# Modulation products inside the last output chunk, and attention outputs turned through the turned-score banks

## What was changed

In attention, both turned output halves go into the next place of the `ps_t` ring instead of a `ps_s` slot (half 0) or `ps_o` (half 1). ScalarE copies them from there back into `osb`, and VectorE divides out of `osb`. The places of the ring are counted by a list of uses. In the tail, the sums are turned ahead of the first output tile of the last chunk, into `ps_t`; the four `h @ A` products stand behind that tile, and the other three tiles follow them. Tanh writes `m32` at a place of its own, no longer over `b_raw`, and so no longer waits for the copies of `b`. VectorE makes the modulation before the last three additions. In the MLP's lead-in the copy of `b`'s first columns comes ahead of the `wdown` cast.

```diff
@@ attention
+        uses = [("rows", 0)] + [(0, s, e) for s in range(LAG) for e in range(MAPS)]
+        for g in range(GROUPS):
+            for k in range(NS):
+                at = g * NS + k + LAG
+                step = [divmod(at, NS) + (e,) for e in range(MAPS)] if at < GROUPS * NS else []
+                uses += step[:MAPS // 2] + [("out", g - 1, 1)] * (g > 0 and k == 0) + step[MAPS // 2:]
+                uses += [("rows", g + 1)] * (k == ROWS_STEP and g + 1 < GROUPS) + [("out", g, 0)] * (k == OUT0_STEP)
+        number = {use: n for n, use in enumerate(uses + [("out", GROUPS - 1, 1)])}
...
             def turn_out(g, c):
                 pe.wait_ge(out_read, 2 * g + c + 1)
-                bank = ps_o[:] if c else ps_s[:, free_slot()]
+                n = out_no(g, c)
+                pe.wait_ge(exped, n - BANKS + 1)
                 for q in range(HALF // P):
-                    mm = nc.tensor.transpose(bank[:, q * P:(q + 1) * P], osb[:, c, q * P:(q + 1) * P], ident[:])
-                mm.then_inc(outs_turned if c else filled, 1)
+                    mm = nc.tensor.transpose(ps_t[:, n % BANKS, q * P:(q + 1) * P], osb[:, c, q * P:(q + 1) * P], ident[:])
+                mm.then_inc(scored_t, 1)
@@ pv, before the first sums of a half
-                if s == FIRST_SUM[0] and g:
-                    pe.wait_ge(outs_divided, g)
-                if s == FIRST_SUM[1]:
-                    pe.wait_ge(out_read, 2 * g + 1)
+                if s in FIRST_SUM and (g or s):
+                    pe.wait_ge(out_read, 2 * g + FIRST_SUM.index(s))
@@ ScalarE
             def read_out(g, c):
                 act.wait_ge(summed, NS * g + LAST_SUM[c] + 1)
+                if g:
+                    act.wait_ge(scaled, 2 * (g - 1) + c + 1)
                 nc.scalar.copy(osb[:, c], ps_o[:]).then_inc(out_read, 1)
+
+            def read_turned(g, c):
+                n = out_no(g, c)
+                act.wait_ge(scored_t, n + 1)
+                nc.scalar.copy(osb[:, c], ps_t[:, n % BANKS]).then_inc(exped, 1)
...
-                        exp(*step)
+                        exp(*step, range(MAPS // 2))
+                    if g and k == 0:
+                        read_turned(g - 1, 1)
+                    if step:
+                        exp(*step, range(MAPS // 2, MAPS))
                     if k == ROWS_STEP and g + 1 < GROUPS:
                         read_rows(g + 1)
+                    if k == OUT0_STEP:
+                        read_turned(g, 0)
             read_out(GROUPS - 1, 1)
+            read_turned(GROUPS - 1, 1)
@@ VectorE
             def reciprocals(g, c):
-                if c:
-                    dve.wait_ge(outs_turned, g + 1)
-                bank = ps_o[:] if c else ps_s[:, next_bank()]
-                nc.vector.reciprocal(rec[:, c], turned(bank)[:, :, D0]).then_inc(rec_done, 1)
-                return bank
+                dve.wait_ge(exped, out_no(g, c) + 1)
+                nc.vector.reciprocal(rec[:, c], turned(c)[:, :, D0]).then_inc(rec_done, 1)
@@ divide
-                nc.vector.tensor_tensor(cols(part), turned(bank)[:, :, 0:D0], over, ALU.mult).then_inc(scaled, 1)
+                nc.vector.tensor_tensor(cols(part), turned(c)[:, :, 0:D0], over, ALU.mult).then_inc(scaled, 1)
                 dve.wait_ge(scaled, 2 * g + c + 1)
-                dve.sem_inc(outs_divided if c else freed, 1)
@@ tail, TensorE
             def turn_sums():
                 pe.wait_ge(sum_ready, 4)
-                pe.wait_ge(y_added, NCH * TT)
                 for t in range(TOK // P):
-                    mm = nc.tensor.transpose(ps_y[0:RR, t // TT, t % TT * P:(t % TT + 1) * P],
+                    mm = nc.tensor.transpose(ps_t[0:RR, t // TT, t % TT * P:(t % TT + 1) * P],
...
                 for t in range(TT):
                     n = c * TT + t
+                    if n == (NCH - 1) * TT:
+                        turn_sums()
+                    if n == (NCH - 1) * TT + 1:
+                        pe.wait_ge(a_ready, 4)
+                        pe.wait_ge(h_loaded, 32)
+                        pe.wait_ge(tanh_ready, 1)
+                        for h in range(NCH):
+                            ha(h)
...
-            pe.wait_ge(a_ready, 4)
-            pe.wait_ge(h_loaded, 32)
-            ha(0)
-            turn_sums()
-            for c in range(1, NCH):
-                ha(c)
@@ tail, ScalarE
             nc.scalar.copy(b_hi[:], b_raw[:]).then_inc(bh_ready, 1)
+            act.wait_ge(sum_turned, 1)
+            nc.scalar.activation(m32[:], ps_t[0:RR].rearrange("p c n -> p (c n)"), ACT.Tanh).then_inc(tanh_ready, 1)
             act.wait_ge(in_loaded, 32)
             act.wait_ge(heads_sum, 1)
             nc.scalar.copy(win[:, 0, HI], raw_in[:]).then_inc(raw_hi, 1)
-            act.wait_ge(sum_turned, 1)
-            act.wait_ge(b_placed, 64)
-            nc.scalar.activation(m32[:], ps_y[0:RR].rearrange("p c n -> p (c n)"), ACT.Tanh).then_inc(tanh_ready, 1)
@@ tail, VectorE
-            add(3)
+            add(3, range(1))
             dve.wait_ge(raw_hi, 1)
...
+            add(3, range(1, TT))
             dve.wait_ge(mod_ready, NCH)
@@ MLP, ScalarE's split_hi
+                if lead:
+                    nc.scalar.copy(bgrp[:, slot], f32(bst[:, bass.ds(g * FG, FG)])).then_inc(b_copied, 1)
                 act.wait_ge(raw_loaded, 48 * g + 16)
...
-                nc.scalar.copy(bgrp[:, slot], f32(bst[:, bass.ds(g * FG, FG)])).then_inc(b_copied, 1)
+                if not lead:
+                    nc.scalar.copy(bgrp[:, slot], f32(bst[:, bass.ds(g * FG, FG)])).then_inc(b_copied, 1)
@@ places
-        m32 = place("mod32", [RR, TOK], rows_at + 16 * kib)
+        m32 = place("mod32", [RR, TOK], parts_at)
```

More of the change, by code:

```diff
@@ L918, in attention_block @@
         scored_t = sem("scored_t")
-        outs_turned = sem("outs_turned")
-        outs_divided = sem("outs_divided")
         exped = sem("exped")
@@ L956, in maps_of, with out_no @@
             return PAIRS * first, PAIRS * first + 1
+        uses = [("rows", 0)] + [(0, s, e) for s in range(LAG) for e in range(MAPS)]
[6 more added lines that the diff above has]
+        number = {use: n for n, use in enumerate(uses + [("out", GROUPS - 1, 1)])}
         def turned_no(g, s, e):
-            rows = min(g + 1 + (s > ROWS_STEP + LAG), GROUPS)
-            return UNITS_T * g + MAPS * s + e + rows
+            return number[g, s, e]
         def rows_no(g):
-            return turned_no(g - 1, ROWS_STEP + LAG, MAPS - 1) + 1 if g else 0
+            return number["rows", g]
+        def out_no(g, c):
+            return number["out", g, c]
         def beside_second(g, s):
@@ L1246, in _, with exp @@
         def _(act):
-            def exp(g, s):
-                if NS * g + s >= PROBS:
+            def exp(g, s, some=range(MAPS)):
+                if some[0] == 0 and NS * g + s >= PROBS:
                     g0, t = (g, s - PROBS) if s >= PROBS else (g - 1, s - PROBS + NS)
                     act.wait_ge(summed, NS * g0 + LAST_READ[t] + 1)
-                for e in range(MAPS):
+                for e in some:
                     n = turned_no(g, s, e)
@@ L1341, in low_tops, with turned @@
                 nc.vector.tensor_tensor(ntop[:, 1], least[:, g % 2], f32(ntop[:, 0]), ALU.subtract).then_inc(tops_split, 1)
-            def turned(bank):
-                return bank.rearrange("p (q e) -> p q e", e=32)
+            def turned(c):
+                return osb[:, c].rearrange("p (q e) -> p q e", e=32)
             def cols(t):
@@ L1349, in reciprocals, with divide @@
             def reciprocals(g, c):
-                if c:
-                    dve.wait_ge(outs_turned, g + 1)
-                bank = ps_o[:] if c else ps_s[:, next_bank()]
-                nc.vector.reciprocal(rec[:, c], turned(bank)[:, :, D0]).then_inc(rec_done, 1)
-                return bank
-            def divide(g, c, bank):
+                dve.wait_ge(exped, out_no(g, c) + 1)
+                nc.vector.reciprocal(rec[:, c], turned(c)[:, :, D0]).then_inc(rec_done, 1)
+            def divide(g, c):
                 differential = layer_of(g).differential
@@ L1381, in body @@
                         if g and k == 0 and n == PER_STEP - 1:
-                            divide(g - 1, 1, reciprocals(g - 1, 1))
+                            reciprocals(g - 1, 1)
+                            divide(g - 1, 1)
                             difference(g - 1, 1)
@@ L1388, in body @@
                         count = entry
-                        bank = reciprocals(g, 0)
+                        reciprocals(g, 0)
                         if g + 1 < GROUPS:
                             least_of_parts(g + 1, count)
-                        divide(g, 0, bank)
+                        divide(g, 0)
                         if g + 1 < GROUPS:
@@ L1409, in _ @@
                 body(g)
-            divide(GROUPS - 1, 1, reciprocals(GROUPS - 1, 1))
+            reciprocals(GROUPS - 1, 1)
+            divide(GROUPS - 1, 1)
```

(4 more changed lines are left out.)

## The computation

```python
xn = _layernorm(x)
# layer 0: differential attention, 32 heads of 16, 8 key heads, rope
aw = softmax(s1) - lam_full * softmax(s2)
attn0 = (aw @ v) * (1.0 - LAMBDA_INIT) @ wo.T
# layer 1: causal attention, 16 heads of 32, used only through A
mod = 0.1 * tanh(attn1 @ A)                 # attn1 includes Wo; A has 16 columns
h = _rmsnorm(xn, ln2_w)
gate = silu(h @ W_in.T + mod * (h @ A) @ B)
mlp = gate * (h @ W_up.T) @ W_down.T
out = x + attn0 + xn + mlp
```

## The kernel as it stood

| | |
|---|---|
| time, median of 3 runs | 2160.35 us (2158.6 to 2160.49) |
| the profiled execution's own time | 2165.18 us |
| its span in the profile | 2163.4 us |
| TensorE (PE) busy | 2057.6 us, 95% |
| VectorE (DVE) busy | 1443.9 us, 67% |
| ScalarE (ACT) busy | 1018.5 us, 47% |
| GpSimd (POOL) busy | 252.4 us, 12% |
| granted TensorE clock, mean | 0.976 |
| 270 to 1512 us (attention): PE / DVE / ACT busy | 1187.60 / 983.48 / 823.83 us of 1242 |
| 1535 to 1615 us (tail): PE / DVE / ACT busy | 66.59 / 48.42 / 14.77 us of 80 |

### Profiler output for the unedited kernel

The page is one execution under the profiler, slowest core; times in us unless marked ns, Lnnn a source line. Parts: engine busy times, 40 slices in busy tenths (PEclk is TensorE's granted clock), DMA queues, the critical chain, the costliest instruction groups (busy, mean ns, idle before and its releaser), DMA issues. The chain is left out here.

```text
span 2163.4 us, 39791 instructions
## 1 busy us (share of the span) xinstructions
PE 2057.6 (95%) x15976; PEld 1364.3 (63%) x15976; DVE 1443.9 (67%) x2354; ACT 1018.5 (47%) x1892; POOL 252.4 (12%) x230
## 2 busy tenths in 40 slices
PE   6999978999999999999999999999979999999998
PEld 5878855555555445555555555555668888888887
DVE  6776657888888888888888887875354344443443
ACT  4433313777777777777777766666311110111100
POOL 2554530000000000000000000001001111111111
PEclk8999985999999999999999999999989999999999
DMA  5645492333333322333334545350531000000002
GB/s 210 229 183 188 176 246 34 51 51 51 52 51 49 45 43 44 51 49 51 51 51 73 110 99 118 78 143 29 222 100 59 1 30 29 29 29 0 30 0 78
DMA packets 96181, 173.74 MB, mean 80 GB/s; under 512 B 30856, under 2 KB 43944, under 8 KB 95032
## 3 DMA queue, kind: packets, MB, share of 16 engines
q1 hardware_dynamic: 96016, 171.43, 32.8%
HBM read 108.43 MB, written 61.11 MB: 78 GB/s over the span
## 5 line engine op out<-in xcount | busy, mean ns | idle before, releaser
L1254 ACT ACTIVATE att_probs<-att_scores_t 128x512 f32<-128x512 f32 x1440 | 775.5, 602 | 326.8 <-PE att_scores_t L1154 227.8
L1315 DVE TENSOR_REDUCE att_neg_tops<-att_scores 128x2 f32<-128x1024 f32 x448 | 526.4, 1220 | 63.8 <-PE att_scores L1083 36.6
L1083 PE MATMUL att_scores<-att_qk_stack 48*128 48x512 f32 (+5 forms) x1440 | 507.9, 414 | 1.9 <-DVE att_neg_tops L1315 1.6
L1136 PE MATMUL att_scores_t<-att_qk_stack 50*128 50x512 f32 (+5 forms) x1440 | 496.1, 413 | 10.9 <-ACT att_probs L1254 9.4
L1203 PE MATMUL att_out<-att_probs,att_v_stack 128*32 128x512 f32 (+3 forms) x3840 | 387.3, 498 | 23.2 <-DVEq L1366 17.8
L1136 PEld LDWEIGHTS att_scores_t<-att_qk_stack 50*128 50x128 f32 (+1 forms) x1440 | 251.3, 187 | 208.6 <-ACT att_probs L1254 148.3
L1740 PE MATMUL ps_gate_up<-ht_all,win 128*128 128x512 f32 x1536 | 365.1, 390 | 14.2 <-ACT b_group L1786 14.2
L1740 PEld LDWEIGHTS ps_gate_up<-ht_all,win 128*128 128x128 f32 x1536 | 289.3, 188 | 74.8 <-issue 14.6
L1318 DVE TENSOR_REDUCE att_neg_tops<-att_scores 128x8 f32<-128x1024 f32 x192 | 234.3, 1224 | 88.2 <-PE att_scores L1097 86.0
L1083 PEld LDWEIGHTS att_scores<-att_qk_stack 48*128 48x128 f32 (+1 forms) x1440 | 257.7, 191 | 27.4 <-DVE att_neg_tops L1315 10.0
L1154 PE MATMUL att_scores_t<-att_masks 64*128 64x64 bf16 (+3 forms) x2016 | 265.5, 205 | 0.0
(11 more groups left out here) (149 smaller groups left out, 2158.5 us busy)
## 6 DMA issues: line engine op xcount, KB each, us to landing
q_parts<-q_parts SPq DMA_DIRECT2D x48, 512.0 KB, 2.8
att_qk_stack<-q_parts SPq DMA_DIRECT2D x144, 128.0 KB
k_parts<-q_parts SPq DMA_DIRECT2D x24, 512.0 KB, 3.9
att_qk_stack<-k_parts SPq DMA_DIRECT2D x144, 64.0 KB
att_qk_stack<-q_parts SPq DMA_DIRECT2D x18, 512.0 KB
att_qk_stack<-k_parts SPq DMA_DIRECT2D x18, 512.0 KB
h_parts<-ht SPq DMA_DIRECT2D x16, 512.0 KB, 4.6
ht_all<-h_parts SPq DMA_DIRECT2D x2, 4096.0 KB, 28.0
```

What stands on the lines that cost most here:

```text
L1083: mm = nc.tensor.matmul(ps_s[:, bank_s + j, to:to + width], q, k, start=not (masked and part and apart(parts)), stop=not masked)
L1136: mm = nc.tensor.matmul(ps_t[:, n % BANKS, to:to + width], k, q, start=part == 0 or not apart(STEPS[s]), stop=diagonal is None)
L1254: nc.scalar.activation(probs[:, (NS * g + s) % PROBS, map_of(g, s, e)], ps_t[:, n % BANKS], ACT.Exp, scale=layer_of(g).scale).then_inc(exp ...
L1315: nc.vector.tensor_reduce(tops[:, par, maps, to], ps_s[:, bank:bank + 2], AX.X, ALU.max, negate=True).then_inc(freed, 1)
```

## On the chip

Change in run time: -0.77%.

The changed kernel takes 2142.67 us (median of 4 runs, 2142.09 to 2148.22) against 2160.0 us before (4 runs, 2158.6 to 2160.49): ratio 0.9923, 95% interval 0.9908 to 0.9937, or 17.3 us less. The profiled execution of after took 2142.42 us.

A forecast was written before the change was run, and what follows sets the result against it. The prediction took TensorE, 95% busy, to set the pace in attention and tail. From 2160.35 us it subtracted 12 us for attention and 12 us for the tail, giving 2136 us, range 2125 to 2150.

The forecast's parts named there:

- two gains of 12 us: Attention and tail: each was forecast to return about 12 us, taking 2160.35 us to 2136 us.
- attention's sum: Attention: 17.8 us of vanished waits, less about 6 us returned as other waits, for a net gain of about 12 us.
- The tail, forecast at 12 us: Tail: TensorE's last 8.5 us cover the modulation, gates start 11.5 us earlier, up to 1.5 us more; about 12 us.
- The vanished wait in attention, 17.8 us: Attention: sums no longer wait for VectorE's division, 17.8 us in 32 waits; 80 more ScalarE copies, 46.9 us, fit idle time.
- What attention gives back, forecast at 6 us: Attention: turned output reaches VectorE some 0.7 us later, 80 times, and the ring gains a user; about 6 us of waits.
- The other side, TensorE standing 0.4 us at each of 80 places: Attention: ScalarE's extra copies make TensorE stand, 32 us lost against 30 gained, 2168 us with some tail cover missed; slower 0.04.

## Review

### Why the prediction was right within its range and half wrong in its parts

The kernel was forecast at 2136 us, range 2125 to 2150, and took 2142.67 us. The main cause of the gain is the tail: with the tail's part of the change alone the kernel took 2145.6 instead of 2159.22 us, 13.6 us less; with attention's part alone 2157.03 us, 2.2 us less with an interval that includes none. Of the two gains of 12 us that were forecast, the tail's came and a little more, and ten of attention's did not. The time stayed within the range because that reached 14 us above the forecast, not because attention's sum was right.

**The tail, forecast at 12 us: right.** The steps were that TensorE's work ends as late as ever but now covers tanh and modulation, that the gates start one addition and a handover later, and that the first gate products no longer run slowly after a long stand. From the start of the tail to the first gate product it took 80.45 us before and 68.43 after, 12.0 us less, where 11.5 was forecast: TensorE's work ended 0.5 us later than assumed, and the handover behind the last addition took 0.95 us, not 2. TensorE stood 1.7 us before the gates instead of 14.2, and the first twelve gate products took 2.98 us instead of 4.39, 1.4 us of the 1.5 allowed.

**The vanished wait in attention, 17.8 us: right.** No wait of the sums for VectorE's division is left in the trace, and ScalarE's 80 copies (47.0 us) fitted into its idle time. With half 0 put back into a score slot (`ps_s`) and only half 1 sent through the ring, groups 2 to 38 of the 40 (the stretch without the half-clock start and without the long division named below) took 17.9 us less than in the kernel before, as much as the wait.

**What attention gives back, forecast at 6 us: this step failed.** The sentence was that this "returns about 6 us as waits for score slots and banks", for a net gain of 12 us. Two things came back, about 15 us, and 2.2 us were left.

- Half 0 never had the wait that the change removes; it only got the longer way. VectorE stood 1.29 us for the turned half, with the copy in between, and 0.67 without it, so its next row maxima, and with them the score slots, came late. With half 0 put back into a score slot and half 1 left in the ring the kernel took 2132.76 us, 9.9 us less than the changed kernel, 9.0 of it in groups 2 to 38. That edit also takes away 40 copies and one use of the ring, which were not tried apart. The direction was foreseen; the 6 us were put in without a working, and as waits. In groups 2 to 38 TensorE's idle time fell by 19.9 us with the change, more than the 17.8 us of the wait, but its busy time rose by 11.0 us for the same instructions; with half 0 put back 5.8 of these were gone. A late slot parts two products that otherwise start together: where the sums started 0.46 us late, only 0.17 us stood as a wait, and the rest was counted as busy time.
- One division of the 80 took 4.33 us instead of 0.42. Its input had moved from PSUM to SBUF, and it met a GpSimd subtraction of 4.54 us that also works in SBUF; it ended 0.29 us behind it. TensorE stood 4.05 us for a score slot and then worked 4.9 us at half clock; the distance between the last two groups' starts was 39.02 us, 5.9 us more than before. With the subtraction held back until that division was done, the distance was 33.00 us and no division was longer than 0.43 us. The time of that kernel, 2140.22 us, is not clear of the changed kernel's: two runs of four took 2137.1 and 2137.5 us, and the other two, of which the one with a trace had a half-clock start 6 us longer, 2142.9. The forecast saw neither engine there: GpSimd was 12% busy and on no list of waits.

The Trainium skill's page "SBUF — State Buffer", section "Who interferes with whom", states that a VectorE instruction with two SBUF inputs contends with a GpSimd instruction that reads SBUF, and that one with at most one such input, outside the two-port modes, does not; it calls the contention for the ports that the two engines share an exclusive lock. The traces agree: 0.42 us beside a running subtraction with one input in PSUM, and 4.33 us with both in SBUF, ending only behind the subtraction.

**The other side, TensorE standing 0.4 us at each of 80 places:** it came true in part, and for half 0. At the 30 turns of the maxima that begin groups of the first layer TensorE stood 0.17 us and its sums began 0.2 or 0.46 us late; half 0's longer way cost 9.9 us, a third of the 32 us named.

### What to carry to other kernels

Send only that buffer the longer way whose old place caused the wait: half 1 needed it, half 0 paid 9.9 us for symmetry. With half 1 alone sent that way the kernel took 12.8 us less than with the tail's part alone (2132.76 against 2145.6 us), though the long division was still there. When an input of VectorE moves from PSUM to SBUF, look for every GpSimd instruction that can run beside it, and order the long ones away; busy shares do not show it, one instruction's longest duration does. Where products overlap on the array, read what a late buffer costs from the distance between fixed instructions, not from the table of waits.

### What the runs showed of the hardware

- A two-input VectorE instruction of 0.42 us took 4.33 us beside a GpSimd subtraction of 4.54 us, and 4.32 us in another kernel with the same meeting; with one input in PSUM it took 0.42 us beside the same subtraction. A reciprocal with one SBUF input took its usual 0.25 us beside it.
- A stand of TensorE of 4.05 us was followed by 4.9 us at a granted clock of 0.51 (the lower of its two levels, 1.2 GHz); the same stand in the kernel with half 0 put back by a little over 3 us at 0.50. The 14.2 us before the gates in the kernel before were followed by about 3 us at 0.50, the 1.7 us there after the change by none (clock 1.00).
- Products on 48 and 50 rows of the array started together; those on 96 and 98 rows started 0.2 to 0.3 us apart.
- The half-clock stretch at attention's start varied between executions: from the first group to the second it took 38.51 us at 0.53 in one and 32.29 us at 0.67 in another, with nearly the same work. Kernels with either form of attention showed both lengths (38.51 and 32.00 us with the old form, 32.29 and 38.53 with the new), so the 6 us are no property of a kernel.
